# Decoder kernel on eight cores: head values earlier, an output bias moved, the last expert by sequence, the first norm on two engines

### What is the reference?

```python
# layer 0
x = layernorm(x + mamba(x))           # mamba(x) = x + out_proj(gated state-space scan of rmsnorm(x) @ in_proj.T)
x = layernorm(x + xattn0(x, ctx))     # 1 head, masked softmax; V = ctx; out = (attn @ ctx) @ Wo.T + bo
x = layernorm(x + choice(x))          # 8 experts, each takes its top 32 tokens, gelu(tanh), output as bf16
# layer 1
x = layernorm(x + linear_attn(x))     # 16 heads, elu + 1 features
x = layernorm(x + xattn1(x, ctx))     # 16 heads of 8: q = x@Wq.T+bq; k = ctx@Wk.T+bk; v = ctx@Wv.T+bv; softmax; @Wo.T+bo
x = layernorm(x + mixture(x))         # 6 experts, top 2: sum_e comb[:, e] * (gelu(x@W1[e]+b1[e]) @ W2[e] + b2[e])

rmsnorm(x) = x * rsqrt(mean(x*x) + 1e-6) * w
layernorm(x) = (x - mean) / sqrt(var + 1e-5)
```

### What does the change do?

- The head values (x_v) are formed right behind the first cross attention's output (c_out), in bank 2 in place of bank 3, and the wait for them moves from the query selection to the first product with values.
- The first cross attention's output bias is added by a one-row matmul into CW (each row of the weights sums to the divisor, so it comes back whole after the division); the GpSimd step c_resid goes away and the residual is read from X.
- The last expert's down projection, addition and statistics are done sequence by sequence, with a bank for each.
- The first norm: its epsilon is in the aggregated statistics (st_rms), the mean square takes one step in place of two, and the scaling of the second sequence is done by ScalarE.
- The orders of all engines (TURNS) are new; TensorE's has 69 fillers in place of 78. Step lists and semaphore names follow and are cut here.

```diff
-N_CONSTANTS = 3 + 2 * 2 * 2
+N_CONSTANTS = 3 + 2 * 2 * 3
...
 TURNS = {
-    "sp": "01010101",
+    "sp": "01100101",
     "pe":
-        "0000010ffff1101gg0ggg0101010000bbbbbb0011110011011010ddd1ddddd0ddd0dd1dd011dddddd1dd0d01dd0dd0000100"
-        "10001g000000010100001011111110111110011110101110101ffffffff001011001010ff1010ggggggg0111ffff0111bb10"
-        "1c01001000e10fff0ffff01c0111d110110010001001000000001001100111011101110010001111111011111111",
+        "000001fffff1101010cc00101d000001b01110011011d00110dd0ddd0dd1dd011dddddd1dd0dd01dd01000010010001h0000"
+        "00001001001011111110111110011110101110101ffffffff0f1011001010ff1010ggggggggg101hhhh0111bb101c0100100"
+        "0e10fff0ffff01c0111d110110010001000100000001000101010110111111111100110111100111111",
     "dve":
-        "0010100001010001010110011011000100101001001001101011011011101011000111000100011010011110001101000011"
-        "011111111100001011001000101011101011011101",
+        "0011000001001001011010011011000100101000100100110101110110111010110001110001000110101111000110100001"
+        "0111111111000010101010001101110011011101",
     "act":
-        "0000001010101011000101111100110100110001100000101110110010110101100001111111000000000011111111010100"
-        "001101110111",
-    "pool": "010011000010111011000111100101",
+        "0010000010100110110010010111101100101100011000001011101100011101011000011111110000000000111111110100"
+        "10001110111011",
+    "pool": "0100100011011011000110110101",
 }
 
 
...
-        st0, st9 = lane("st0_", [P, GB, 9]), lane("st9_", [P, GB, 9])
+        st_rms, st0, st9 = (lane(f"st{name}_", [P, GB, 9]) for name in ("rms", "0", "9"))
...
             def c_cw(g):
                 pe.wait_ge(*at(g, "x_k_sb"))
-                rows_times(g, 2, CT[g], piece["wo0"], "c_cw")
+                pe.wait_ge(*loaded("rows"))
+                for b in range(GB):
+                    place = bank[g][2][:, b * P:(b + 1) * P]
+                    mm(place, tri[0:1, :], piece["xbo0"][0:1, :], start=True, stop=False)
+                    last = mm(place, CT[g][:, b, :], piece["wo0"], start=False, stop=True)
+                last.then_inc(sig("c_cw", g), 1)
...
             def x_v(g):
                 pe.wait_ge(*loaded("heads"))
-                rows_times(g, 3, CT[g], piece["wv1"], "x_v")
+                pe.wait_ge(*at(g, "c_cw_sb"))
+                rows_times(g, 2, CT[g], piece["wv1"], "x_v")
...
                     if part == 0:
                         pe.wait_ge(*loaded("select"))
-                        pe.wait_ge(*at(g, "x_v_sb"))
                     pe.wait_ge(*at(g, f"x_q_{'hml'[part]}"))
...
                 def step(g):
+                    if n == 0:
+                        pe.wait_ge(*at(g, "x_v_sb"))
                     pe.wait_ge(counted["x_p"][g], 2 * n + 2)
...
+                    k = 0 if e == NE1 - 1 and b == 0 else 3 - e % 2
                     for f in range(FT1):
-                        last = mm(bank[g][3 - e % 2][:, b * P:(b + 1) * P],
+                        last = mm(bank[g][k][:, b * P:(b + 1) * P],
                                   HFW[g][:, e % 4, f * W + b * P:f * W + (b + 1) * P], we2[:, e, f, :],
                                   start=(f == 0), stop=(f == FT1 - 1))
-                    last_read[g, 3 - e % 2] = (counted["e_acc"][g], e + 1) if e < NE1 - 1 else at(g, "n5_res")
-                    if b == GB - 1:
+                    last_read[g, k] = (counted["e_acc"][g], e + 1) if e < NE1 - 1 else at(g, f"n5_res{b}")
+                    if b == GB - 1 or e == NE1 - 1:
                         last.then_inc(counted["e_down"][g], 1)
                 return step

...
                 m_seg(0), m_seg(1), c_kt, c_m, x_k, m_yb(0), m_yb(1), c_cw, m_out,
-                c_bias, c_xt, c_scores, c_pt, c_out,
+                c_bias, c_xt, c_scores, c_pt, c_out, x_v,
...
-                x_xt, x_v, x_q, x_sel(0), x_sel(1), x_sel(2), x_max(0), x_max(1), x_max(2), x_max(3), x_nmt,
+                x_xt, x_q, x_sel(0), x_sel(1), x_sel(2), x_max(0), x_max(1), x_max(2), x_max(3), x_nmt,
...
-                for stats, eps in ((st0, LN_EPS / 4), (st9, LN_EPS)):
+                for stats, eps in ((st_rms, RMS_EPS), (st0, LN_EPS / 4), (st9, LN_EPS)):
...
             def m_stats(g):
 
+                if g == 0:
+                    dve.wait_ge(constants, N_CONSTANTS)
                 dve.wait_ge(x_in[g], 16)
-                moments(g, X[g], "m", st9[g], 6).then_inc(sig("m_moments", g), 1)
+                moments(g, X[g], "m", st_rms[g], 9).then_inc(sig("m_moments", g), 1)
                 dve.wait_ge(*at(g, "m_moments"))
-                dve.tensor_tensor(sm[0][g][:, 0:GB], mv[g][:, :, 0], mv[g][:, :, 0], ALU.mult)\
-                   .then_inc(sig("m_sq", g), 1)
-                dve.wait_ge(*at(g, "m_sq"))
-                dve.scalar_tensor_tensor(sm[7][g][:, 0:GB], mv[g][:, :, 1], RMS_EPS, sm[0][g][:, 0:GB],
-                                         ALU.add, ALU.add).then_inc(sig("m_ms", g), 1)
+                for b in range(GB):
+                    mean, var = mv[g][:, b, 0:1], mv[g][:, b, 1:2]
+                    last = dve.scalar_tensor_tensor(sm[7][g][:, b:b + 1], mean, mean, var, ALU.mult, ALU.add)
+                last.then_inc(sig("m_ms", g), 1)
 
             def m_norm(g):
                 dve.wait_ge(*at(g, "m_rstd"))
-                for b in range(GB):
-                    dve.tensor_scalar(R[g][:, b, :], X[g][:, b, :], sm[6][g][:, 32 + b:33 + b], None, ALU.mult)\
-                       .then_inc(sig(f"m_norm{b}", g), 1)
+                dve.tensor_scalar(R[g][:, 0, :], X[g][:, 0, :], sm[6][g][:, 32:33], None, ALU.mult)\
+                   .then_inc(sig("m_norm0", g), 1)
 
...
             def c_res(g):
-                dve.wait_ge(*at(g, "c_resid"))
                 dve.wait_ge(*at(g, "c_rsum"))
                 dve.wait_ge(*at(g, "c_out"))
                 for b in range(GB):
                     last = dve.scalar_tensor_tensor(R[g][:, b, :], bank[g][0][:, b * P:(b + 1) * P],
-                                                    sm[2][g][:, b:b + 1], R[g][:, b, :], ALU.mult, ALU.add)
+                                                    sm[2][g][:, b:b + 1], X[g][:, b, :], ALU.mult, ALU.add)
                 last.then_inc(sig("n1_res", g), 1)
 
...
                     spot = VPAIR[g][:, :, :, 48 * j:48 * j + HD]
                     last = dve.tensor_tensor(
                         spot,
-                        bank[g][3][:, 0:W].rearrange("p (b t j q) -> p b t j q", b=GB, t=NH // 2, j=2)[:, :, :, j],
+                        bank[g][2][:, 0:W].rearrange("p (b t j q) -> p b t j q", b=GB, t=NH // 2, j=2)[:, :, :, j],
...
-                    last.then_inc(sig("n5_res", g) if e == NE1 - 1 else counted["e_acc"][g], 1)
-                return step
+                    last.then_inc(counted["e_acc"][g], 1)
+                return step
+
+            def e_last(g):
+
+                e = NE1 - 1
+                dve.wait_ge(counted["e_acc"][g], e)
+                for b in range(GB):
+                    dve.wait_ge(counted["e_down"][g], NE1 + b)
+                    dve.scalar_tensor_tensor(R[g][:, b, :], bank[g][2 * b][:, b * P:(b + 1) * P],
+                                             sm[6][g][:, b * NE1 + e:b * NE1 + e + 1], R[g][:, b, :],
+                                             ALU.mult, ALU.add).then_inc(sig(f"n5_res{b}", g), 1)
+                    dve.wait_ge(*at(g, f"n5_res{b}"))
+                    dve.bn_stats(st9[g][:, b, 0:6], R[g][:, b, :]).then_inc(sig(f"n5_stats{b}", g), 1)
+                for b in range(GB):
+                    dve.wait_ge(*at(g, f"n5_stats{b}"))
+                    last = dve.bn_aggr(mv[g][:, b, :], st9[g][:, b, :])
+                last.then_inc(sig("n5_mom", g), 1)
...
                 c_max, c_rsum, c_pt, c_res, norm_stats(1), norm_rows(1),
-                f_max, f_prob, f_top(0), f_top(1), f_top(2), f_top(3), f_slots, f_gathered,
+                x_v, f_max, f_prob, f_top(0), f_top(1), f_top(2), f_top(3), f_slots, f_gathered,
                 f_hid(0), f_hid(1), f_hid(2), f_hid(3),
                 f_res, norm_stats(2), norm_rows(2),
                 l_kfeat, l_qfeat, l_heads, l_div, res(3, 1, "l_out", "l_resid"), norm_stats(3), norm_rows(3),
-                x_v, x_qparts, x_max(0), x_max(1), x_max(2), x_max(3), x_max(4), x_max(5), x_max(6), x_max(7),
+                x_qparts, x_max(0), x_max(1), x_max(2), x_max(3), x_max(4), x_max(5), x_max(6), x_max(7),
                 x_shift, x_div, res(4, 2, "x_out", "x_resid"), norm_stats(4), norm_rows(4),
-                e_rank, e_comb, e_ct, e_acc0, e_acc(0), e_acc(1), e_acc(2), e_acc(3), e_acc(4), e_acc(5),
-                norm_stats(5), norm_rows(5),
+                e_rank, e_comb, e_ct, e_acc0, e_acc(0), e_acc(1), e_acc(2), e_acc(3), e_acc(4), e_last, norm_rows(5),
             ])
...
+            def m_norm(g):
+                act.wait_ge(x_in[g], 16)
```

(28 more changed lines are left out.)

### Where does the old version spend its time?

How to read it: one execution, slowest core, us unless ns; L and a number is a source line. 1 busy time by engine, 2 the same in 40 slices (tenths; PEclk the granted TensorE clock), 3 DMA queues, 4 the chain that set the end, 5 groups by cost and what they waited for, 6 DMA issues and landing times.

```text
span 145.0 us, 3147 instructions; the slowest of 8 cores (144.2 to 145.0 us)
## 1 busy us (share of the span) xinstructions
PE 134.0 (92%) x1215; PEld 93.7 (65%) x1215; DVE 90.9 (63%) x324; ACT 70.4 (49%) x156; POOL 29.3 (20%) x48
## 2 busy tenths in 40 slices
PE   6979999999989999999999999998999999999950
PEld 2466476576445656876776595465546787998950
DVE  1558889849587468344564587994844086443882
ACT  3058979571120793255713445128829873383200
POOL 8310506772311300212001300410001001000011
PEclk9999999999999999999999999999999999999998
DMA  4959999998720000000000000000000000000002
GB/s 111 159 108 362 332 351 309 327 368 247 175 42 5 0 0 0 7 0 5 0 0 5 0 0 5 0 2 5 5 5 5 0 0 0 7 0 0 0 0 72
DMA packets 4758, 10.93 MB, mean 75 GB/s; under 512 B 514, under 2 KB 3528, under 8 KB 4360
## 3 DMA queue, kind: packets, MB, share of 16 engines
q1 hardware_dynamic: 4744, 10.74, 25.1%
HBM read 9.66 MB, written 1.05 MB: 74 GB/s over the span
## 4 chain that ended last, share of the span: by engine, by line
PE 63%; DVE 20%; ACT 8%; issue 4%; POOL 2%; POOLq 1%; DVEq 0%; ACTq 0%
PE bank L851 8%; PE bank L870 6%; PE bank L659 6%; DVE sm L913 5%; PE bank L423 4%; PE bank L411 4%; PE bank L430 4%; PE bank L738 3%; DVE A L974 3%; PE bank L448 3%; PE bank L435 3%; PE bank L630 3%; PE bank L642 2%; POOL sm L1557 2%; ACT L1338 2%
## 5 line engine op out<-in xcount | busy, mean ns | idle before, releaser
L1557 POOL TENSOR_TENSOR sm<-mv,neg_half 128x2 f32<-128x2 f32 x12 | 8.3, 695 | 75.2 <-DVE mv L921 75.2
L423 PE MATMUL bank<-warm 128*128 128x512 bf16 x78 | 21.2, 380 | 0.0
L1517 ACT ACTIVATE HF<-bank,w_shapes 128x256 f32<-128x256 f32 x24 | 9.6, 479 | 8.7 <-PE bank L851 6.9
L913 DVE TENSOR_REDUCE sm<-bank 128x4 f32<-128x512 f32 (+2 forms) x20 | 11.0, 601 | 3.9 <-PE bank L761 2.1
L851 PE MATMUL bank<-T,w_mixture 128*128 128x256 f32 x48 | 12.7, 387 | 0.0
L1353 ACT ACTIVATE A<-bank 128x256 f32<-128x256 f32 (+1 forms) x12 | 4.6, 383 | 15.7 <-PE bank L659 7.5
L1338 ACT ACT_TABLE_LOAD x9 | 11.5, 1283 | 0.9 <-PEq L1683 0.7
L870 PE MATMUL bank<-w_mixture,HF 128*128 128x128 f32 x96 | 11.9, 276 | 0.0
L870 PEld LDWEIGHTS bank<-w_mixture,HF 128*128 128x128 f32 x96 | 11.7, 192 | 0.3
L423 PEld LDWEIGHTS bank<-warm 128*128 128x128 bf16 x78 | 7.4, 100 | 5.5 <-issue 0.4
L1353 ACT ACTIVATE T<-bank 128x256 f32<-128x256 f32 x10 | 3.8, 384 | 14.3 <-PE bank L430 14.3
(11 more groups left out here) (217 smaller groups left out, 268.0 us busy)
## 6 DMA issues: line engine op xcount, KB each, us to landing
w_choice<-in_w_choice SPq DMA_DIRECT2D x1, 2064.0 KB, 13.4
w_choice_down<-in_w_choice_down SPq DMA_DIRECT2D x1, 2048.0 KB, 18.9
w_mixture<-in_w_mixture SPq DMA_DIRECT2D x1, 1552.0 KB, 22.9
KS<-k_parts SPq DMA_DIRECT2D x4, 192.0 KB, 4.3
w_select<-in_w_select SPq DMA_DIRECT2D x1, 672.0 KB, 19.8
k_parts<-KPART SPq DMA_DIRECT2D x4, 128.0 KB, 4.2
w_cross<-in_w_cross SPq DMA_DIRECT2D x1, 384.0 KB, 9.3
X<-in_x SPq DMA_DIRECT2D x2, 128.0 KB, 3.8
```

What stands on the lines that cost most here:

```text
L423: mm(bank[g][k][:], dense[:, 0:P], dense, start=True, stop=True)
L913: return dve.tensor_reduce(out_, in_, AX.X, op, negate=negate)
L1517: act.activation(HFW[g][:, e % 4, f * W:(f + 1) * W], bank[g][e % 2][:, f * W:(f + 1) * W], ACT.Gelu, bias=piece["b1"][:, FT1 * e + f:FT1 ...
L1557: pool.tensor_tensor(sm[6][g][:, 0:GB], mv[g][:, :, 1], neg_half[:], ALU.pow)\
```

### How fast was the old version?

| what | value |
| --- | --- |
| time, median of 3 runs | 146.97 us (146.83 to 147.2) |
| profiled execution, own time | 146.93 us |
| its span, slowest core | 145.0 us (all cores 144.2 to 145.0) |
| mean granted TensorE clock, by core | 0.990 to 0.995 |
| TensorE matmul busy | 134.0 us (92%), fillers of L423 among it: 21.2 us |
| VectorE busy | 90.9 us (63%) |
| ScalarE busy | 70.4 us (49%) |
| GpSimd busy | 29.3 us (20%) |
| chain that ended last, by engine | TensorE 63%, VectorE 20%, ScalarE 8%, issue 4%, GpSimd 2% |

### What happened to the run time?

Run time went up by 1.9%.

| what | before | changed |
| --- | --- | --- |
| time, median | 146.97 us (146.83 to 147.92, 5 runs) | 150.33 us (149.7 to 150.63, 3 runs) |
| ratio to before, 95% interval | | 1.0191 (1.0133 to 1.0248) |
| profiled execution, own time | 146.93 us | 149.7 us |
| span by core | 144.2 to 145.0 us | 146.0 to 147.8 us |
| granted TensorE clock by core, mean | 0.990 to 0.995 | 0.971 to 0.988 |

Two further executions of the changed kernel, in which two and four cores ran at a clock of 0.82, are left out. The change made the kernel 1.9% slower.

A forecast was written before the change was run, and what follows sets the result against it. With TensorE 92% busy overall but each stage set by something else, four parts were priced: start +0.6, cross attention +0.1, heads -0.8, tail -0.4, sum -0.5 us, giving 146.5 us, range 145.3 to 147.7.

The forecast's parts named there:

- The start: First norm: its second half queues on ScalarE behind the preamble, so T comes 0.6 us later; cost +0.6 us.
- Nine fillers fewer: TensorE's order: nine filler matmuls go in all, noted under the cross attention without a price of their own.
- Cross attention: Bias matmuls and head values (0.6 us TensorE, 0.5 us VectorE per lane) come in, GpSimd's addition leaves; +0.1 us.
- Heads: Head stages of both lanes: head values' work no longer delays query projection, query split and first maxima; -0.8 us in all.
- lane 0's query projection: Heads, lane 0: head values' matmuls stood before the projection though ScalarE had T ready at 81.57; -0.3 us.
- lane 1's query split: Heads, lane 1: head values' VectorE work held back the split, whose input was ready at 95.7; -0.2 us.
- less work beside the maxima: Heads: less VectorE and TensorE work beside the first maxima gives perhaps -0.3 us more.
- The first term: Heads, lane 0: the query projection starts earlier without the head values' matmuls before it; -0.3 us.
- Tail: Last expert: first sequence treated while the second is multiplied, other lane's last steps moved ahead; saves about 0.4 us.

### Why was the prediction wrong: the clock fell twice, and the start alone cost more than all gains?

The main cause of the measured outcome is the first norm's second half on ScalarE. ScalarE does it behind its preamble, T (lane 0's normalised and transposed tile) comes 0.8 us later on every core, and on cores whose TensorE clock first rose late, at 5.68 us or later, TensorE stands idle for 1.55 us (0.99 for the norm, 0.56 for T) and then runs at half clock for about 3 us. With both halves on VectorE again and all else as changed the kernel took 1.0051 times the kernel before, against 1.0191 with the change whole; with this part alone put into the kernel before it took 1.0075. The second cause is a clock that falls to 0.50 once more near 34 to 41 us, worth 1.26 us on a core; it needs the stretch from 20 to 37 us thinned of its fillers and, on most cores, the late T as well, which is why undoing the norm returns more than the norm costs alone. T1 below is the moment at which lane 1's tile T begins, and with the clock held means the changed kernel with the norm on VectorE and three fillers put back near 33 us.

Point by point:

- **The start, forecast at +0.6 us from T alone.** The mechanism was right: T queues behind the bias spread. Its size was 0.81 us (1.37 less 0.56 us from the w_gram copy, ScalarE's first copy of a TensorE product, to T). The step of the prediction that failed is that it stopped at the latency and never asked what TensorE does meanwhile. It was busy 1.44 of the 3 us from 6 to 9 us, against 2.04 in the kernel before, and where its clock had risen late it fell again: lane 1's T then begins at 12.44 to 12.45 us, where a core that keeps its clock has it 4.81 us after the w_gram copy, on the slowest core 11.76. That is another 0.69 us. With six fillers put into the idle stretches, T as late as ever, the fall vanished on all eight cores, four of them with a late rise, and the kernel took 1.0100 in place of 1.0191. The Trainium skill (TensorE: Matmul & The Clock Gate, "What's actually happening") has the array at 1.2 GHz after idling and 2.4 GHz when busy; the profiled executions agree, with 0.50 and 1.00 as the only levels in them.
- **Nine fillers fewer, noted and given no price.** This is the second step that failed. With 1 filler left between 28 and 37 us, where there had been 8 from 32 to 36 alone (core 0), seven of eight cores fell to 0.50 near 34 to 41 us, and eight matmuls in that stretch took 1.67 us in place of 1.06. Three fillers put back there, in stretches of 0.33 and 0.52 us that were idle anyway, removed it on all cores, and the kernel took 1.0133 in place of 1.0191, with intervals that overlap. It depends on the moment too, and so on the norm: in the three kernels with the stretch thin (the changed one, the one with six fillers at the start, the one with the norm undone), the ten cores that fell there had T1 6.14 to 6.73 us behind the first rise of their clock, and the fourteen that did not had 4.51 to 5.80 or 6.83 to 7.45. No core of the kernel before lay in that range (4.25 to 5.90); the late T brings cores into it, and with the norm back on VectorE only 1 of 8 lay there and fell. With the old fillers and the late T four cores lay in it and none fell, so the fillers do hold the clock.
- **Cross attention, forecast at +0.1 us.** With the clock held, lane 0's second norm comes 0.43 us later after T1 (25.66 against 25.23), but its first norm, ahead of this stage, is already 0.37 late (17.17 against 16.80). The stage itself takes 8.49 us in place of 8.43, and 8.37 with the bias put back on GpSimd, so this term was about right.
- **The new order of VectorE, not in the sum.** The 0.37 us at the first norm are mostly this, read from the trace and not undone in a run: lane 1's 0.68 us product now goes ahead of lane 0's skip and gate, and the gate begins 0.34 us later. The start loses by it as well: lane 1's norm now goes ahead of a step of lane 0, so T1 comes 4.19 us after lane 1's input has landed in place of 3.54, which with the norm on VectorE decided T1 on seven of eight cores. The forecast read the edits of the steps, and not the new order strings, which moved steps that no edit names.
- **Experts of the first layer, not in the sum.** Another 0.35 us is lost between lane 1's second norm and lane 0's third (54.66 - 38.50 against 53.90 - 38.09). The head values' additions on VectorE (0.48 us at 50.42) fall into time that VectorE had free there: the step behind them starts as late as lane 0 already was. What is new is one idle stretch of VectorE between two of its own steps near 56 us, 0.46 us where the neighbours have 0.10, on every core; these 0.36 us are the loss. What holds VectorE there the traces do not show.
- **Heads, forecast at -0.8 us** (0.3 for lane 0's query projection, which was to start once the head values' matmuls no longer stood before it, 0.2 for lane 1's query split, 0.3 for less work beside the maxima). With the clock held, from the fourth norm to the fifth lane 0 takes 31.39 us against 31.61, lane 1 28.36 against 28.41: -0.2 and -0.05. The first term failed outright: lane 1's transposes still stand before lane 0's query projection and a filler took the place of the head values' matmuls, so the projection begins 1.71 us after lane 0's rows in both kernels (83.76 - 82.05 on a core with full clock, 81.91 - 80.20 before). The work taken out was not what the stage waited for.
- **Tail, forecast at -0.4 us.** From lane 1's fifth norm to the last norm of lane 0 takes 19.92 us against 20.25: -0.33. This term came out, and it is the largest gain in the change; no run takes the last expert's steps back alone.

Summed on the slowest core: T1 later by 1.02 us (0.81 late T, 0.69 half clock, less 0.48 since this core's clock rose, and its w_gram copy came, earlier than on the slowest core before), 1.26 us for the second fall, 0.47 us for the rest: 2.75 us, 145.05 to 147.80.

### What carries over to other kernels?

Before work is moved to an engine that "has time", look at what stands ahead of it in that engine's order, and at what the engine that waits for it does meanwhile: here 0.8 us of waiting cost TensorE half its clock on half of the cores. Fillers are not waste to be trimmed: count them as part of the design, keep them wherever TensorE idles, and read the granted clock of every core over narrow windows after each change, not only on the slowest core. When orders change together with steps, compare the order on each engine, since a step that no edit names can be what moved; a ruler from one early event to each later norm shows within hundredths of a microsecond in which stage it happened.

### What did the runs show of the hardware?

- The half clock set in while TensorE was busy: on core 3 it fell inside a run of matmuls without a gap (busy 1.00 of the microsecond from 9 us, 3.00 of the 3 behind it, at 0.50), after the idle stretches at 7 to 9 us. Who looks for the cause in the slow stretch itself finds nothing.
- A core's share of luck is large: of one kernel, in one execution, some cores fell twice (147.7 to 147.8 us), some once (146.0 to 146.6 us). The time of the launch is that of the worst. The luck lies in when the clock first rises, 3.90 to 7.18 us under the same 13 warm-up matmuls. In the three kernels with half of the first norm on ScalarE and no fillers at the start, all 14 cores whose clock rose at 5.68 us or later lost it again near 9 to 10 us, and all 10 with 4.84 or earlier kept it; the landing of the first weights (4.20 to 5.55 us, and 3.80 to 5.33) does not separate them.
- VectorE stood idle for 0.46 to 0.48 us at the same place in its program, between two steps of its own, on all eight cores of all seven kernels with the changed program, where its neighbours have 0.10. With the norm shared a MATCH_VALUE_LOAD stands there, with the norm on VectorE a MAX8. The two kernels with the old program have no such stretch.
- A one-row matmul is not a small matmul. The four one-row passes per lane (L533) take 321 ns at the median, the 128-row ones between them (L534) 326, and alternating they start some 0.21 us apart, so that context times weights takes 1.57 us per lane, to the start of the next matmul, where it took 0.44. The Trainium skill (TensorE: Matmul & The Clock Gate, "Why this matters for your kernels") says that a small contraction by itself takes as long as a full one; the trace agrees. It also says (TensorEngine Tiling (Array Packing), "Key Properties") that changing the tiling mode drains the engine. That would fit the slower pace of the alternating pairs; no run here separates it.
